# Last experts turned with copied weights, a shorter chain of moments, and u taken ahead in the convolution

**Trace summary.** The page is one execution under the profiler, slowest core; times in us unless marked ns, Lnnn a source line. Parts: engine busy times, 40 slices in busy tenths (PEclk is TensorE's granted clock), DMA queues, the critical chain, the costliest instruction groups (busy, mean ns, idle before and its releaser), DMA issues.

```text
span 684.9 us, 11182 instructions
## 1 busy us (share of the span) xinstructions
PE 536.6 (78%) x3380; PEld 392.9 (57%) x3380; DVE 404.1 (59%) x1300; ACT 284.1 (41%) x665; POOL 192.8 (28%) x187
## 2 busy tenths in 40 slices
PE   2598977657887998714888999898966799999970
PEld 1285663555655887613676667667643467666650
DVE  4457879798463433367648656959346455555545
ACT  2646665454241655421202246271720345555540
POOL 1102212725262555503122000214044032322330
PEclk9859999876888999956799599999986899999995
DMA  7910000404012222296000000000122111111107
GB/s 231 289 54 1 0 1 1 141 21 134 0 41 75 74 75 75 63 321 280 0 1 0 1 1 1 17 16 28 29 94 54 38 41 43 40 48 40 43 24 184
DMA packets 45053, 44.89 MB, mean 66 GB/s; under 512 B 8148, under 2 KB 40037, under 8 KB 44269
## 3 DMA queue, kind: packets, MB, share of 16 engines
q1 hardware_dynamic: 34917, 31.16, 15.4%
q0 software_dynamic: 4544, 9.35, 4.3%
q10 hardware_dynamic: 5536, 3.68, 1.9%
HBM read 31.79 MB, written 12.38 MB: 64 GB/s over the span
## 4 chain that ended last, share of the span: by engine, by line
PE 36%; DVE 13%; ACT 2%; issue 2%; DMA 2%; POOL 1%; SPq 0%; POOLq 0%; DVEq 0%; ACTq 0%
PE psum L1966 5%; PE psum L1980 5%; PE psum L1967 5%; PE psum L1793 3%; PE psum L1710 3%; PE psum L1973 3%; PE psum L1762 2%; DVE conv_idft L2154 2%; PE psum L1803 2%; DVE x L2428 1%; PE psum L1746 1%; PE psum L1832 1%; PE psum L1820 1%; DVE xat_rxT L2303 1%; PE psum L1720 1%
## 5 line engine op out<-in xcount | busy, mean ns | idle before, releaser
L2460 POOL DMA_INDIRECT slot_rows<-xat_xn_all,xat_slot_i x32 | 30.7, 961 | 130.8 <-DVE xat_slot_i L2224 122.2
L2466 POOL DMA_INDIRECT outputs<-xat_xn,kT x39 | 37.2, 954 | 97.2 <-DVE xat_xn L2418 97.2
L2039 ACT ACTIVATE arena<-psum 128x512 f32<-128x512 f32 x64 | 32.9, 611 | 58.8 <-PE psum L1793 58.6
L1411 POOL DMA_INDIRECT outputs<-first_o,arena x39 | 37.7, 967 | 40.0 <-DVE first_o L1336 40.0
L2407 DVE TENSOR_SCALAR arena<-psum 128x512 f32<-128x512 f32 x39 | 27.0, 692 | 30.5 <-PE psum L1966 30.5
L2116 ACT ACTIVATE arena<-arena 128x512 f32<-128x512 f32 x39 | 24.6, 630 | 45.3 <-DVE arena L2407 45.3
L2412 DVE TENSOR_TENSOR arena<-arena,psum 128x512 f32<-128x512 f32 x39 | 26.8, 687 | 27.3 <-ACT arena L2116 26.4
L1980 PE MATMUL psum<-ffn_down,arena 128*128 x312 | 41.4, 276 | 0.6 <-DVE xat_xn L2418 0.6
L2154 DVE TENSOR_REDUCE conv_idft<-psum 128x4 f32<-128x1024 f32 x32 | 37.4, 1209 | 7.5 <-PE psum L1762 7.1
L1966 PE MATMUL psum<-ffn_up,xat_qT 128*128 x78 | 40.9, 607 | 0.0
L1967 PE MATMUL psum<-ffn_up,xat_qT 128*128 x78 | 40.5, 601 | 0.0
(11 more groups left out here) (387 smaller groups left out, 1342.8 us busy)
## 6 DMA issues: line engine op xcount, KB each, us to landing
ffn_up<-in_ffn_up SPq DMA_DIRECT2D x1, 4096.0 KB, 16.0
arena<-slot_rows SPq DMA_DIRECT2D x39, 64.5 KB, 1.8
kT<-slot_rows SPq DMA_DIRECT2D x39, 64.5 KB, 1.8
kT<-in_ctx SPq DMA_DIRECT2D x1, 2048.0 KB, 9.1
arena<-in_ctxT SPq DMA_DIRECT2D x4, 512.0 KB, 6.4
arena<-outputs SPq DMA_DIRECT2D x8, 256.0 KB, 5.6
arena<-outputs ACTq DMA_DIRECT2D x8, 256.0 KB, 6.2
ffn_down<-in_ffn_down SPq DMA_DIRECT2D x1, 2048.0 KB, 19.7
```

Source lines behind the costliest of these rows:

```text
L1411: pool.indirect_dma_start(out=outputs_d, out_offset=bass.IndirectOffsetOnAxis(ap=row[:, n % ROW_LANES, D:D + 1].bitcast(U32), axis=0), in_ ...
L2039: act.activation(prob[:, s, hd, :, :], bank[RING[n % 4]].rearrange("p (a t) -> p a t", a=2), ACT.Exp, scale=XD ** -0.5).then_inc(probs_rea ...
L2466: pool.indirect_dma_start(out=outputs_d, out_offset=bass.IndirectOffsetOnAxis(ap=row[:, n % ROW_LANES, D:D + 1].bitcast(U32), axis=0), in_ ...
```

**Timings so far.**

| what | value |
|---|---|
| median of three runs | 689.45 us |
| profiled execution, its time and its span | 686.76 us, 684.9 us |
| TensorE matmul, VectorE, ScalarE, GpSimd busy | 78%, 59%, 41%, 28% of the span |
| 55 to 150 us (layer 0): TensorE, VectorE busy | 73.05, 78.74 of 95 us |
| 290 to 372 us (convolution): TensorE, VectorE busy | 51.15, 52.58 of 82 us, granted clock 0.76 |
| 540 to 662 us (last experts): TensorE, VectorE, ScalarE busy | 122.00, 64.59, 62.23 of 122 us, granted clock 0.99 |

**Task.**

```python
x = x + retention(layernorm(x))                 # layer 0
x = x + depool(layernorm(x), ctx)               # rmsnorm inside
x = x + experts0(layernorm(x))
u = layernorm(x) @ Win.T + bin_                 # layer 1: long convolution by FFT
x = x + (irfft(rfft(u, n) * rfft(k, n)) + u * Dp) @ Wout.T + bout
x = x + cross_attention(ctx, layernorm(x), masks)
xn = layernorm(x) * ln_gamma + ln_beta          # last experts: E=8, K=2, F=512, D=128
gate, up = split(xn @ gate_up_w[e])             # 128 -> 2 * 512
out += comb[:, e] * (silu(clip(gate, -10, 10)) * up @ down_w[e])
```

**Change tried.** In the last experts VectorE and ScalarE copy the gate and the up weights of the next tile to a buffer, from which TensorE takes them as stationary weights, so that the products come out turned and no transposes of h are left; the loop has one stage less. The moments take one instruction per tile for mean and variance, and the inverse root goes from eleven instructions to eight. In layer 0 TensorE turns the routed rows after the second half of the scores. In the convolution u has two buffers, its copies stand ahead of the products, TensorE makes both first u before the first transform, and ScalarE sets the mask instead of GpSimd.

```diff
 def rsqrt(vec, steps, out, v, tmp):
...
-    steps.done(vec.tensor_scalar(tmp.bitcast(I32), v.bitcast(I32), 1, None, ALU.logical_shift_right))
-    steps.wait()
-    steps.done(vec.tensor_scalar(out.bitcast(I32), tmp.bitcast(I32), -1.0, RSQRT_MAGIC, ALU.mult, ALU.add))
-    for _ in range(3):
...
-        steps.done(vec.tensor_tensor(tmp, out, out, ALU.mult))
-        steps.wait()
-        steps.done(vec.scalar_tensor_tensor(out=tmp, in0=tmp, scalar=-0.5, in1=v, op0=ALU.mult, op1=ALU.mult))
-        steps.wait()
-        steps.done(vec.scalar_tensor_tensor(out=out, in0=tmp, scalar=1.5, in1=out, op0=ALU.add, op1=ALU.mult))
+
+    do(vec.tensor_scalar(out.bitcast(I32), v.bitcast(I32), -0.5, RSQRT_MAGIC, ALU.mult, ALU.add))
+    do(vec.tensor_tensor(tmp, out, out, ALU.mult))
+    do(vec.tensor_tensor(tmp, tmp, v, ALU.mult))
+    do(vec.scalar_tensor_tensor(out=tmp, in0=tmp, scalar=-10.0 / 3.0, in1=tmp, op0=ALU.add, op1=ALU.mult))
+    do(vec.scalar_tensor_tensor(out=out, in0=tmp, scalar=5.0, in1=out, op0=ALU.add, op1=ALU.mult))
+    do(vec.tensor_tensor(tmp, out, out, ALU.mult))
+    do(vec.scalar_tensor_tensor(out=tmp, in0=tmp, scalar=-27.0 / 1024.0, in1=v, op0=ALU.mult, op1=ALU.mult))
+    steps.done(vec.scalar_tensor_tensor(out=out, in0=tmp, scalar=9.0 / 16.0, in1=out, op0=ALU.add, op1=ALU.mult))
...
 def pair_moments(core, vec, steps, cols, out, minus, twice, signal):
...
-    steps.done(vec.tensor_tensor(mean, raw[:, cols, 1], raw[:, cols, 4], ALU.add))
-    steps.done(vec.tensor_tensor(diff, raw[:, cols, 1], raw[:, cols, 4], ALU.subtract))
-    do(vec.tensor_tensor(var, raw[:, cols, 2], raw[:, cols, 5], ALU.add))
-    steps.done(vec.tensor_scalar(mean, mean, -0.5, None, ALU.mult))
-    steps.done(vec.tensor_scalar(var, var, 1.0 / D, 0.0 if twice else LN_EPS, ALU.mult, ALU.add))
-    do(vec.scalar_tensor_tensor(out=diff, in0=diff, scalar=0.25, in1=diff, op0=ALU.mult, op1=ALU.mult))
-    do(vec.tensor_tensor(var, var, diff, ALU.add))
-    if twice:
-
-        do(vec.tensor_scalar(var, var, 1.0 + LN_EPS, LN_EPS * LN_EPS, ALU.mult, ALU.add))
+    for t in range(cols.start, cols.stop):
+        steps.done(vec.bn_aggr(both[:, t, :], raw[:, t, :]))
+    steps.wait()
+    do(vec.tensor_scalar(var, both[:, cols, 1], 1.0 + LN_EPS if twice else 1.0,
+                         LN_EPS * LN_EPS if twice else LN_EPS, ALU.mult, ALU.add))
     rsqrt(vec, steps, r, var, tmp)
     steps.wait()
-    vec.tensor_tensor(minus[:, cols], mean, r, ALU.mult).then_inc(signal, 1)
+    vec.scalar_tensor_tensor(out=minus[:, cols], in0=both[:, cols, 0], scalar=-1.0, in1=r, op0=ALU.mult,
+                             op1=ALU.mult).then_inc(signal, 1)
...
                 make_scores(i, 0)
-                if i >= 2:
-                    turn_routed(i - 2)
                 if i:
                     make_kernel(i - 1, 7)
                 make_scores(i, 1)
+                if i >= 2:
+                    turn_routed(i - 2)
                 make_o(i)
...
             def make_u(i):
 
                 pe.wait_ge(cxnT_ready, i + 1)
+                wait_tiles(pe, u_copied, i)
                 for j in range(PAIR):
                     mm = pe.matmul(bank[1][:, part(j)], cxnT[:, part(j)], cwin[:, :], start=True, stop=True)
                 mm.then_inc(u_ready, 1)
@@ -1708,7 +1709,7 @@
                 for m in range(4):
                     for j in range(2):
                         mm = pe.matmul(bank[SPECTRUM[i % 2] + m // 2][:, part(m % 2, S)].rearrange("p (s d) -> p s d", s=2),
-                                       dft[:, j, part(m)], u[:, j:PAIR:2, :], start=(j == 0), stop=(j == 1))
+                                       dft[:, j, part(m)], u[i % 2][:, j:PAIR:2, :], start=(j == 0), stop=(j == 1))
                     if m % 2:
...
             for i in range(2):
                 turn_conv(i)
                 make_u(i)
+            for i in range(2):
                 transform(i)
...
-            def gate_and_up(n, at):
+            def gate_and_up(n):
                 s = n % 2
                 pe.wait_ge(rowT_ready, n + 1)
                 wait_tiles(pe, h_ready, n - 1)
-                pe.matmul(bank[GATE[s]], rowT[:, s, :], ff["up"][:, bass.ds(at, F1)], start=True, stop=True).then_inc(gate_ready, 1)
-                pe.matmul(bank[UP[s]], rowT[:, s, :], ff["up"][:, bass.ds(at + F1, F1)], start=True, stop=True).then_inc(up_ready, 1)
-
-            def turn_h(n):
+                for a, (out, there, ready) in enumerate(((GATE[s], gate_staged, gate_ready), (UP[s], up_staged, up_ready))):
+                    pe.wait_ge(there, n + 1)
+                    for c in range(chunks):
+                        mm = pe.matmul(bank[out][:, part(c)], staged[:, s, a, part(c)], rowT[:, s, :],
+                                       start=True, stop=True)
+                    mm.then_inc(ready, 1)
+
+            def down(n, at):
                 pe.wait_ge(h_ready, n + 1)
-                wait_tiles(pe, hT_ready, n)
-                for c in range(chunks):
-                    mm = pe.transpose(bank[HT][:, part(c)], h[:, n % 2, part(c)], ident[:, :])
-                mm.then_inc(h_turned, 1)
-
-            def down(n, at):
-                pe.wait_ge(hT_ready, n + 1)
                 wait_tiles(pe, out_copied, n)
                 for c in range(chunks):
                     mm = pe.matmul(bank[OUT][:, 0:D], hT[:, n % 2, part(c)], ff["down"][:, bass.ds(at + c * D, D)],
@@ -1988,11 +1987,9 @@
                 if is_tile(n + 1):
                     turn_row(n + 1)
                 if is_tile(n):
-                    gate_and_up(n, pe.snap(columns[2 * s], min_val=0, max_val=(E - 1) * 2 * F1))
+                    gate_and_up(n)
                 if is_tile(n - 1):
-                    turn_h(n - 1)
-                if is_tile(n - 2):
-                    down(n - 2, pe.snap(columns[2 * s + 1], min_val=0, max_val=(E - 1) * chunks * D))
+                    down(n - 1, pe.snap(columns[2 * s + 1], min_val=0, max_val=(E - 1) * chunks * D))
...
+                    if i == 0:
+                        core.wait_loaded(act, "xat")
+                        core.wait_loaded(act, "qmask")
+                        act.activation(qmask[:, :], qmask[:, :], ACT.Identity, bias=w["rows"][:, 2:3],
+                                       scale=w["rows"][:, 1:2]).then_inc(masks_set, 1)
...
-            def copy_h(n):
-                act.wait_ge(h_turned, n + 1)
-                wait_tiles(act, out_ready, n - 1)
-                act.activation(hT[:, n % 2, :], bank[HT], ACT.Copy).then_inc(hT_ready, 1)
+            columns = [act.alloc_register(f"xat_up_column{c}") for c in range(2 * LANES)]
+
+            def stage_up(n):
+                if n % LANES == 0:
+                    act.reg_load(columns, column_at[0:1, bass.ds(2 * n, 2 * LANES)])
+                wait_tiles(act, up_ready, n - 1)
+                at = act.snap(columns[2 * (n % LANES)], min_val=0, max_val=(E - 1) * 2 * F1)
+                act.activation(staged[:, n % 2, 1, :], ff["up"][:, bass.ds(at + F1, F1)], ACT.Copy).then_inc(up_staged, 1)
 
             def step(n):
                 if is_tile(n + 1):
                     copy_row(n + 1)
+                    stage_up(n + 1)
                 if is_tile(n):
                     activate(n)
-                if is_tile(n - 1):
-                    copy_h(n - 1)
...
+            act.wait_ge(tables_ready, 1)
+            stage_up(0)
...
             conv_moments(1)
             copy_u(0)
             combine(2)
+            copy_u(1)
             products(0)
             conv_moments(2)
-            copy_u(1)
             combine(3)
+            copy_u(2)
             products(1)
             conv_moments(3)
-            copy_u(2)
             add_conv(0)
             pair_moments(core, vec, steps, part(0, PAIR), st, less, False, moments_ready)
+            copy_u(3)
             products(2)
-            copy_u(3)
             add_conv(1)
             products(3)
...
+            def stage_gate(n):
+                if n % LANES == 0:
+                    vec.reg_load(columns, column_at[0:1, bass.ds(2 * n, 2 * LANES)])
+                wait_tiles(vec, gate_ready, n - 1)
+                at = vec.snap(columns[2 * (n % LANES)], min_val=0, max_val=(E - 1) * 2 * F1)
+                vec.tensor_copy(staged[:, n % 2, 0, :], ff["up"][:, bass.ds(at, F1)]).then_inc(gate_staged, 1)
+
+            vec.wait_ge(tables_ready, 1)
+            stage_gate(0)
+
...
                 if is_tile(n):
@@ -2406,15 +2425,17 @@
                     wait_tiles(vec, h_ready, n - 1)
                     vec.tensor_scalar(clipped[:, s, :], bank[GATE[s]], -GATE_LIMIT, GATE_LIMIT, ALU.max,
                                       ALU.min).then_inc(gate_clipped, 1)
+                    if is_tile(n + 1):
+                        stage_gate(n + 1)
                     vec.wait_ge(gate_active, n + 1)
                     vec.wait_ge(up_ready, n + 1)
-                    wait_tiles(vec, h_turned, n - 1)
```

(58 more changed lines are left out.)

**Outcome.** Change in run time: -4.4%.

The kernel takes 657.35 us (median of four runs, 653.67 to 663.75) against 688.83 us before: a ratio of 0.9555, 95% interval 0.9501 to 0.9608. The profiled execution took 653.67 us.

A forecast was written before the change was run, and what follows sets the result against it. The prediction took TensorE to bound the kernel in the last experts' loop, where the change acts most. Savings of 15 + 1 + 8 + 4 = 28 us lead from 689.45 to about 662 us, range 651 to 673.

The forecast's parts named there:

- The loop: Last experts' loop: without four transposes a tile needs about 2.78 us; 39 tiles save about 15 us, one stage less about 1.
- The strongest way to slower: Last experts: VectorE's gate-weight copy held up beside GpSimd's scatters, a tile grows to 4 us, time 710 us; slower 0.02.
- The first layer: First layer, VectorE busy 79 of 95 us: shorter chains and the later turn of routed rows together save 4 us.
- The later turn of the routed rows: First layer: counted together with the shorter chains in one saving of 4 us, with no size of its own.
- The convolution: Convolution stage: shorter chains (about 0.7 us each), mask off GpSimd, and part of 13.3 us waiting for u save 8 us.

**Why the prediction was right, and which terms were not.**

The measured gain has two main causes of about equal size: the new loop of the last experts and the shorter chains of moments in the first layer. The loop alone gave a ratio of 0.9806 (0.9746 to 0.9865), about 13 us. The shorter chains gave 0.9768 (0.9696 to 0.9841), about 16 us, when shortened in the first layer alone, and 0.98 (0.9747 to 0.9853) when shortened everywhere. The product of the ratios of loop, all chains, convolution and later turn, each changed alone, is 0.9806 x 0.98 x 0.996 x 0.9969 = 0.954; the whole change measured 0.9555 (0.9501 to 0.9608).

- **The loop, forecast at 15 us and 1 us for its shorter end: right within 2 us.** TensorE fills a tile before and after; without the four transposes a tile takes 2.79 instead of 3.16 us, forecast 2.78, and 39 tiles give 14.4 us. From the first turned row to the last product of down the loop took 127.1 us before and 113.1 us with the loop alone changed. That is 14.0 us, so the microsecond for the shorter end does not show.
- **The strongest way to slower, VectorE's copy held up by GpSimd's scatters until a tile takes 4 us: it did not happen, and the loop hardly put it to the test.** The copies took 419 ns on average and fitted beside Silu; the scatters took 957 ns each, before 954. But no copy overlapped a scatter for more than 0.13 us: each began as a scatter was ending, or after it. The Trainium skill, "SBUF — State Buffer", section "Who interferes with whom", says that VectorE and GpSimd share one pair of ports under an exclusive lock. In the convolution the trace agrees: steps of 1.09 and 1.20 us instead of about 0.17 while GpSimd adds. What a copy would cost beside a whole scatter, no run here shows.
- **The first layer, "I put at 4 us": the term that was sized too small.** VectorE was busy for 79 of 95 us there, and its time came back whole, not as a fraction: the 125.3 us from 60 us to the start of that layer's last bn_stats became 115.9 us with the chains shortened there alone, and VectorE's busy time fell from 97.2 to 87.8 us, 9.4 us each. (Averaged over the three traces with the old code and the two with short chains, the stretch lost 8.8 us and VectorE 7.6 us.) TensorE's granted clock in these two stretches was 0.84 and 0.87; that it adds something is not excluded.
- **Added up by instructions, the shorter chains of the first layer come to the same size.** One chain with the second norm's epsilon went from 3.43 us (100.60 to 104.03) to 2.36 us (94.02 to 96.38, chains alone shortened), that of the routed rows from 3.22 us (88.75 to 91.97) to 2.35 us (84.61 to 86.96), and that of the rmsnorm loses three steps of 0.21 us. That is 1.07 + 0.87 + 0.63 = 2.57 us per pair, about 10 us for four pairs. From 60 us to the first combining of expert rows the kernels with the old chains took 235.5, 231.2 and 234.0 us (mean 233.6), those with short ones 223.7 and 222.6 us (mean 223.2): 10.4 us. The times say 13 to 16 us; the two traces with short chains are of the slowest executions of their kernels (675.17 and 675.44 us, medians 671.59 and 671.22), which leaves part of the difference out of the count. The Trainium skill, "VectorE: DVE Perf Modes", section "Rules for kernel authors", advises to cut the number of chained VectorE instructions, not their semaphores. The trace agrees: each step that waits for the one before starts about 0.20 us after it.
- **The later turn of the routed rows, put in the same 4 us: open.** Alone it measured 0.9969 (0.9925 to 1.0014). The stretch from 60 us to the combining was 228.5 us with it, 5.1 us under the mean of 233.6, from one trace.
- **The convolution, "I take 8 us for the stage": the term that failed.** The stage does get shorter, by 7.7 us with short chains (76.7 to 69.0 us), by 4.7 us with the new order alone (two buffers for u, its copies ahead of the products) and by 5.4 us in the whole change, but the kernel shows no gain from it. The attention stage behind it then takes 172.8 us (short chains) and 171.1 us (new order) instead of 164.8 us, with its own code unchanged in the second case. Its matmul records are the same in number, and TensorE is busy 148.4 us (short chains) instead of 138.5 us at a granted clock of 0.82 instead of 0.88. The new order alone measured 0.996 (0.991 to 1.001); with the convolution's part left out of the whole change the kernel took 656.1 us, a ratio of 0.9549 (0.9483 to 0.9615), no slower than with it. Loop, first-layer chains and later turn alone give 0.9806 x 0.9768 x 0.9969 = 0.955, which leaves nothing of the measured 0.9555 for this stage; a gain of a few microseconds would hide in the intervals. The forecast priced a stage and took its gain as the kernel's.
- **Within the convolution the new order moved a wait rather than removing one.** With the order alone changed, the transforms' wait of 13.3 us for the copy of u is gone, and the wait for the normalised rows grew from 16.0 to 27.2 us. TensorE's listed waits in the stage came to 33.1 us before, 31.7 with the new order alone, 28.7 with short chains in the old order and 28.5 with both: the chains shorten the wait, the order hardly does.

The sum of 28 us against 31.5 measured (688.83 to 657.35) thus stands on a right loop, a first layer more than twice as large as forecast, and a convolution whose gain the times do not show. That the two wrong terms nearly cancel is luck.

Open is why the clock of the attention stage falls when the convolution ends sooner. It was 0.87 to 0.89 in the four traces with the old convolution, 0.85 in the two with the new order and 0.82 in the two with short chains in the old order, so it goes with the code and not with the single execution; what sets it off, no run shows. Where the chains are short everywhere, those of the attention stage are short too, and that can have a part in it.

The profiles before and after, compared alone, mislead by some microseconds. The last rows of x landed at 14.91 us in the one and at 11.63 us in the other; in the kernels with one part changed they landed between 12.2 and 13.3 us. The burst of retention products ran at half clock before (0.63 us per pair of records) and at full clock after (0.39). It ran at full clock with all but the convolution's part too, and at half clock in the five kernels with one part changed, so it may come from the parts together; no run takes that apart. What it can have given is small: the combining of expert rows started at 280.3 us (whole change) and 280.2 us (all but the convolution), and at 283.7 and 282.6 us with short chains alone, some 3 us, in which the later turn has its share.

**What to carry to other kernels.**

Price a chain of small instructions at its full length where its engine is busy most of the stretch (here 79 of 95 us), and count how often it runs. A stage that gets shorter is not yet a kernel that gets shorter: add up the stages behind it too, and time each part alone against the same kernel. Where TensorE is full, choosing the stationary operand so that the result comes out turned pays the transposes back (here 0.37 us of 3.16 per tile), if the engines that copy the weights have room.

**What the runs showed of the hardware.**

- The stretch from the first combining of expert rows to the first turned row of the last experts, convolution and attention together, took 241.5 (before), 242.5 (loop alone), 241.8 (turn alone), 242.4 (chains in the first layer), 241.8 (all chains), 243.1 (convolution alone) and 241.5 us (all but the convolution). The convolution in it varied from 68.8 to 76.7 us. Only the whole change came below, at 238.6 us. Each is one trace.
- Weights of 128 columns that change with every product cost almost nothing more than 512 moving columns: gate and up took 1.79 instead of 1.72 us per tile, with loads of 192 ns each beside the products.
- The granted clock of one burst, the retention products at the start of layer 0, differs from kernel to kernel. Before, TensorE paused for 7.59 us (21.68 to 29.27), the granted clock was 0.50 from 40 to 45 us, which is 1.2 GHz, and the burst ended after 47 us. After, it paused for 4.79 us, the granted clock was 1.00 (2.4 GHz) from 33 to 38 us, and the burst ended after 38 us. It ran at full clock with all but the convolution's part too (pause of 4.68 us), and at half clock in the five kernels with one part changed (pauses of 5.81 to 7.26 us). That the pause decides it is not shown.
